# The second layer's transpose writes its result with rows outermost

## The edit

t holds, per head, 87 columns n for each of 32 row indices i. Before, i was innermost, and an outlook matmul of band `row` read the elements n * 32 + row. Now n is innermost: the transpose reads z as before and writes t with a step of 87 elements between the neighbours of a 32-wide block row, and the outlook matmul reads 87 neighbouring elements.

```diff
             dve.wait_ge(z_ready, K * (NH * i + hs + 1))
             past(dve, o_raw, NB * (NG * i + hs // HC))
-            dve.transpose(t[:, hs % TSLOTS, :], z[:, hs % ZSLOTS, :]).then_inc(t_ready, 1)
+            dve.transpose(t[:, hs % TSLOTS, :].rearrange("p (i n) -> p n i", n=TC),
+                          z[:, hs % ZSLOTS, :].rearrange("p (n x) -> p n x", x=SX)).then_inc(t_ready, 1)
 
         def pe_values(pe, i, g, s):
@@
                     for h in range(HC):
-                        turned = t[:, (HC * g + h) % TSLOTS, :].rearrange("p (n i) -> p n i", i=IP)
+                        turned = t[:, (HC * g + h) % TSLOTS, row * TC:(row + 1) * TC]
                         mm = pe.matmul(OB[kb][32 * h:32 * h + 32, k * TC:(k + 1) * TC],
-                                       v[:, row, HD * h:HD * (h + 1)], turned[:, :, row],
+                                       v[:, row, HD * h:HD * (h + 1)], turned,
                                        start=True, stop=True)
                 mm.then_inc(o_raw, 1)
```

## The program it belongs to

```python
v = x @ Wv
patches = ...   # per output cell (28 x 28, stride 2) the 3 x 3 neighbours of v
a = softmax((pooled @ Wa + ba).reshape(..., HEADS, 9, 9) * SCALE)
out = jnp.einsum('bnhpq,bnqhd->bnphd', a, patches)
# the nine results of each cell are added back to its 3 x 3 pixels
y = ...
x = x + (y @ Wp + bp)
```

## The kernel as it stood

| what | before |
|---|---|
| time, median of 3 runs | 9164.59 us |
| span of the profiled execution | 9173.7 us |
| TensorE busy | 8934.0 us, 97% |
| VectorE busy | 5889.0 us, 64% |
| ScalarE busy | 4123.9 us, 45% |
| outlook matmuls (L975), 21504 | 1321.7 us busy, 14% of the chain that ended last |
| transposes (L940), 384 | 1168.7 us busy, 3062 ns each |

### One profiled run, no edit

One profiled execution on the slowest core, in us unless ns is written; L12 is line 12 of the kernel. 1 busy time (PEld: TensorE's weight loads), 2 busy tenths in 40 slices (PEclk: granted clock), 3 DMA queues, 4 the chain that ended last, 5 costly groups with the idle time before them and its releaser, 6 DMA issues. The chain is left out here.

```text
span 9173.7 us, 193903 instructions
## 1 busy us (share of the span) xinstructions
PE 8934.0 (97%) x74372; PEld 6113.4 (67%) x74372; DVE 5889.0 (64%) x8560; ACT 4123.9 (45%) x8995; POOL 1552.6 (17%) x1297
## 2 busy tenths in 40 slices
PE   7999999999999999999999979999999999999999
PEld 4555555655555555555555557777777777777777
DVE  5665666666666666666666656666676666667665
ACT  3444444444444444444444434444544444455454
POOL 1111111111111111111111112222222222222222
PEclk9999999999999999999999989999999999999999
DMA  1101101001010010110100112222222222222222
GB/s 26 42 21 31 32 21 42 21 21 42 21 42 21 21 42 21 31 32 21 42 21 21 32 41 65 65 65 65 65 61 62 65 65 64 62 62 61 63 62 60
DMA packets 95558, 394.69 MB, mean 43 GB/s; under 512 B 14065, under 2 KB 14961, under 8 KB 88882
## 3 DMA queue, kind: packets, MB, share of 16 engines
q1 hardware_dynamic: 95026, 387.29, 14.9%
HBM read 233.09 MB, written 154.14 MB: 42 GB/s over the span
## 5 line engine op out<-in xcount | busy, mean ns | idle before, releaser
L940 DVE STREAM_TRANSPOSE t<-z 96x2784 f32<-96x2784 f32 x384 | 1168.7, 3062 | 519.8 <-PE l_bank L975 437.2
L357 POOL TENSOR_TENSOR prob<-prob,rtotal 128x1176 f32<-128x1176 f32 x256 | 559.5, 2186 | 4794.5 <-DVE rtotal L352 4794.5
L975 PE MATMUL l_bank<-t,v 96*32 96x87 f32 x21504 | 1321.7, 366 | 16.1 <-DVE t L940 16.1
L951 PE MATMUL l_bank<-wv,xn 96*96 96x96 f32 x14336 | 1271.9, 249 | 29.6 <-ACT v L959 29.6
L951 PEld LDWEIGHTS l_bank<-wv,xn 96*96 96x96 f32 x14336 | 1235.2, 165 | 88.6 <-ACT v L959 45.3
L975 PEld LDWEIGHTS l_bank<-t,v 96*32 96x32 f32 x21504 | 1131.8, 134 | 183.8 <-issue 35.9
L319 DVE TENSOR_TENSOR logit<-l_bank,bias 128x294 f32<-128x294 f32 x1024 | 427.4, 460 | 1258.5 <-PE l_bank L310 1257.9
L308 PE MATMUL l_bank<-kbd,q 128*64 128x196 f32 x4096 | 1120.9, 355 | 24.7 <-DVE kbd L263 23.3
L239 PE MATMUL l_bank<-xn,wqkv 96*128 96x392 f32 (+1 forms) x3072 | 1098.1, 504 | 17.2 <-ACT q L250 13.6
L934 ACT ACTIVATE z<-a 32x252 f32<-32x252 f32 (+1 forms) x2304 | 928.7, 403 | 372.6 <-DVE t L940 189.5
L391 ACT ACTIVATE pt<-l_bank 128x384 f32<-128x384 f32 x1024 | 474.6, 489 | 1060.0 <-PE l_bank L366 1059.7
(11 more groups left out here) (94 smaller groups left out, 10642.0 us busy)
## 6 DMA issues: line engine op xcount, KB each, us to landing
rows<-x_scratch SPq DMA_DIRECT2D x512, 294.0 KB, 3.6
x<-in_x SPq DMA_DIRECT2D x32, 2352.0 KB, 12.9
x_scratch<-x SPq DMA_DIRECT2D x32, 2352.0 KB, 10.6
out<-rows SPq DMA_DIRECT2D x256, 294.0 KB, 3.0
wqkv<-in_w_qkv SPq DMA_DIRECT2D x1, 436.5 KB
wa<-in_w_a SPq DMA_DIRECT2D x1, 364.5 KB, 3.4
mask_sb<-in_mask SPq DMA_DIRECT2D x1, 196.0 KB
rel_sb<-in_rel SPq DMA_DIRECT2D x1, 147.0 KB
```

The lines of the kernel that those rows point to most:

```text
L357: pool.tensor_tensor(pr, pr, rtotal[:, :].unsqueeze(2).broadcast_to([128, PAIRS * HEADS, NTOK]), ALU.mult).then_inc(prob_ready, 1)
L940: dve.transpose(t[:, hs % TSLOTS, :], z[:, hs % ZSLOTS, :]).then_inc(t_ready, 1)
L951: mm = pe.matmul(VB[kb % 2][0:CH, k * CH:(k + 1) * CH], xn[:, s, kc, f, 2 * row:2 * row + K, :].rearrange("p r x -> p (r x)"), wv[:, kc, c ...
L975: mm = pe.matmul(OB[kb][32 * h:32 * h + 32, k * TC:(k + 1) * TC], v[:, row, HD * h:HD * (h + 1)], turned[:, :, row], start=True, stop=True)
```

## On the chip

Run time went up by 9.9%.

The changed kernel takes 10070.83 us (median of 4, 10057.32 to 10075.71), beside 9166.24 us for the kernel before on the same chip (4 runs, 9161.89 to 9168.69). The ratio is 1.0985, with a 95% interval of 1.0969 to 1.1001. So the time rose by 905 us, 28.3 us for each of the 32 images.

The account below looks back on a forecast made before the run. The prediction took TensorE to bound the second layer: 9165 us, less 420 for cheaper outlook matmuls, plus 65 given back by the norms, about 8810. It predicted 8830 us, with a range of 8640 to 9430.

Parts of the forecast that it names:

- if the write costs nothing more: VectorE's transposes, writing in steps of 87 elements, take no longer than before; the sum is then about 8810 us.
- strongest rival: On VectorE the scattered write slows the transposes, ending near 9330 us; called nearly as likely, with slower given 0.38.
- The rival's price: VectorE's scattered write costs 0.7 ns more an element, judged from a pooling add, making a transpose 5.0 us.
- the growth beside the projection: If the write is slow, the fourth gap of an image grows by some 2 us.
- Its path: Slower transposes lengthen three gaps an image by 5.5 us each, the fourth by some 2: some 18 us against 13 saved.
- The gain on the matmuls: Second layer's outlook matmuls take 40 to 44 ns, not 61.4: about 3.3 us a group, 420 us in all.
- The give-back by the norms: VectorE's late norms hold up the transposes after the first group by about 2 us an image, 65 us.
- The slack: On VectorE, three transposes and a wait end just before the outlook matmuls start: only 0.4 us is spare.

## Looking back

### Why the prediction was wrong

The forecast was 8830 us (8640 to 9430), with faster as the likeliest. It came out at 10070.83 us, 9.85% above the 9166.24 before, and outside the range.

**The main cause.** VectorE's transpose, now writing in steps of 87 elements, takes 6.57 us instead of 3.06, and most of the difference lies on the path. Three transposes stand between the last outlook matmul of a group and the first of the next, since all three wait for the last outlook matmul of the group before. They took 9.6 us beside about 10 us of value matmuls, and now take 19.3. The write changed alone, with the old read of one element in 32 (the kernel then multiplies by wrong attention weights, with the same work), took 10349.35 us (one run): 1183 us over before, where 384 transposes of 3.51 us more are 1347 us. The read changed alone, with the old transpose (wrong weights again, same work), took 8679.35 us; from there the scattered write adds 1391 us. Not all of these 1391 us are waiting. By TensorE's timelines its waits in an image grow by 34.8 us, of the 42.1 us by which twelve transposes are longer, and its outlook matmuls by 8.5 us, because they run at a lower clock. Five kernels whose matmuls read 87 neighbours (in the second one runs of 3, with a write step of 3 elements) rank by the transpose time per head:

| transposing one head | kernel time |
|---|---|
| 3.06 us (old write) | 8679 us |
| 3.96 us (step of 3) | 8989 us |
| 6.12 us (old write, done twice; one run) | 9895 us |
| 6.57 us (step of 87, the change) | 10071 us |
| 7.10 us (step of 88) | 10236 us |

Between neighbours in this table 1 us of transpose costs some 310 to 420 us of time. 384 would be each one in full on the path and nothing else changed, so values near it, like the 397 from the first row to the change, are a coincidence of the two parts.

**The step that failed** is the likeliest case of the sum, "if the write costs nothing more", with 8810 us. The write does cost: among transposes of 2048 elements, run by themselves, one with neighbours took 2.31 us and one in steps of 87 elements 4.88 us. In the kernel it is 3.51 us on each transpose, 384 times. The prediction had named a dearer write as its strongest rival, but gave it too little chance and, as follows, too low a price.

**The rival's price was too low as well.** It took 0.7 ns an element from a pooling add with a write step of 64 elements, so 5.0 us a transpose and 9330 us. Measured were (6.57 - 3.06) / 2784 = 1.26 ns an element. The 0.7 does not come out of the numbers given for it: 0.72 us measured against 0.35 expected, over 196 elements, is 1.9 ns an element. An add of 0.49 us, which the trace before shows as well, would give 0.7. As a price for a step of 64 it happens to be near: transposes of 2048 elements took 3.62 us at a step of 64 and 2.31 with neighbours, 0.64 ns an element. But the step here is 87, at which they took 4.88. And the add's longest time was no clean measure of its write: with the matmuls reading neighbours and nothing else changed, no add of this kind took over 0.53 us. What made it longer beside the old reads was not isolated. The rival also put the growth beside the projection at some 2 us an image, where the change shows 8.9. Its path was right: with 3.51 us more for each transpose and these 8.9 its own sum would be 3 x 10.1 + 8.9 - 13.2 us an image (10.1 is three times 3.51 less the 0.4 us that were spare), which would give about 10000 us (an estimate).

**The gain on the matmuls was right in kind and too small.** The forecast was 40 to 44 ns each instead of 61.4, taken from smaller matmuls of the first layer that came every 44 ns; with the read changed alone they took 26 ns. That is 5.9 us a group at full clock, not 3.3. As a trio this is 78 ns for 87 columns, 0.90 ns a column, near the 0.86 of the logits' matmuls, so the 2.1 ns a column of before were the read of one element in 32. In the changed kernel only part of the gain arrived. The outlook matmuls take 27.3 us an image, against 41.0 before and 18.8 with the read changed alone; the difference is 8.5 x 32 = some 270 us, for which the prediction had no term. TensorE now stands idle before an outlook stretch, and its granted clock over the four stretches of one image was 0.56 to 0.64, a mix of its two levels of 2.4 and 1.2 GHz. The clock goes with the waiting: where ordinary transposes were done twice, so that VectorE was as late without any scattered write, it fell in the same way and the kernel took 9894.87 us (one run).

**The give-back by the norms** was called 2 us an image. With the read changed alone the first gap grew from 10.3 to 17.7 us in the mean. The norms of the next image still wait for their rows from DRAM, and the transposes stand behind them on VectorE. First before, where the outlook stretch ended at 7097.83 and the transposes began at once, then with the read alone, where it ended at 7084.28 and they began 6.8 us later:

```profile
7094.07 2.43 DVE L794 TENSOR_SCALAR xn<-rows,norm 96x196 f32<-96x196 f32 x8 [5.76 <-DMA rows<-x_scratch]
7097.96 6.03 DVE L940 STREAM_TRANSPOSE t<-z 96x2784 f32<-96x2784 f32 x2 [1.45 <-PE l_bank L975]
```

```profile
7085.91 5.29 DVE L794 TENSOR_SCALAR xn<-rows,norm 96x196 f32<-96x196 f32 x8 [5.49 <-DMA rows<-x_scratch]
7091.12 8.98 DVE L940 STREAM_TRANSPOSE t<-z 96x2784 f32<-96x2784 f32 x3
```

The mechanism held, at more than three times its size. Part of the rest is that the same eight norms took 5.29 us instead of 2.43; they now ran beside GpSimd's folding of the results, but no run shows that this is why. In that kernel the matmuls' gain (22.2 us an image) is three times what the first gap gives back (7.4).

**The slack** was read rightly: beside the values of a group, the three transposes left 0.4 us free. This is why nearly every further microsecond of transpose showed there: the second and third gap grew by 18.7 us together, of the 21.1 us by which their transposes are longer.

### What to carry to other kernels

A layout that one engine reads more cheaply can be dearer for another to write. Before moving a stride from a read to a write, price both with the very step they will have, and look which engine has slack in that gap: here 21504 cheap reads were bought with 384 writes that stood almost in full on the path. An intermediate layout can take most of the gain: with the 87 columns in threes, so that the write has a step of 3 and the matmul reads runs of 3 neighbours, the matmul went from 61 to 31 ns, the transpose only from 3.06 to 3.96 us, and the kernel from 9166 to 8989 us. And an engine that is made to wait can lose more than the wait: here its clock fell too, for some 270 us.

### What the runs showed of the hardware that was not expected

- VectorE, fp32, 2048 elements on 96 partitions, each instruction timed once: a transpose takes 2.31 us at a step of 1 or 2 elements, 2.85 at 3 (2016 elements), 3.60 to 3.84 at 4 to 64 and at 96, 4.88 at 87. A step on the read side costs the same (3.61 at 64, 4.87 at 87). A copy goes from 1.22 to 1.90 (64) and 2.52 us (87). At 2784 elements a step of 88 takes 7.10 us and one of 87 6.57; which large steps are bad is open.
- TensorE, three matmuls of 87 columns into three strips of 32 partitions: 26 ns each with neighbouring moving elements, 31 ns with runs of 3, 61 ns with one element in 32. The last did not depend on the clock: with the write changed alone an outlook stretch of 168 took 10.23 us at a granted clock of 0.84 and 10.24 at 0.80, and 10.26 before, at 1.00. The read of neighbours did: 4.38 us at 1.00, 7.13 at 0.59. The Trainium skill, "TensorE: Matmul & The Clock Gate", section "Wait — 56ns, not 53.3ns?", gives some 25 ns as the least from one matmul's start to the next. The 26 ns agree with it, but also with three matmuls side by side at 0.90 ns a column, and no run here tells the two apart.
